# Local attention in two stacked layers: masked quarter of the scores left out, residual a step later, tokens transposed later

**Trace summary.** How to read it: one execution, slowest core, us unless ns; L and a number is a source line. 1 busy time by engine, 2 the same in 40 slices (tenths; PEclk the granted TensorE clock), 3 DMA queues, 4 the chain that set the end, 5 groups by cost and what they waited for, 6 DMA issues and landing times.

```text
span 929.3 us, 29421 instructions
## 1 busy us (share of the span) xinstructions
PE 880.3 (95%) x10794; PEld 757.8 (82%) x10794; DVE 825.9 (89%) x1699; ACT 688.0 (74%) x1521; POOL 625.8 (67%) x632
## 2 busy tenths in 40 slices
PE   5999999999789999999998999798999999998998
PEld 3688788888678888888887999587888888887998
DVE  4699999996899999999997787799999999997785
ACT  2567666766578888888886666597888888887564
POOL 3576777663678777778774444776877777774563
PEclk9999999999899999999999999899999999999999
DMA  6300100000000000000000000100000000000011
GB/s 197 96 3 4 40 4 4 4 2 4 1 2 2 2 2 2 2 2 2 2 2 2 12 2 1 24 2 2 2 2 2 2 2 2 1 2 1 18 32 46
DMA packets 17869, 12.45 MB, mean 13 GB/s; under 512 B 5012, under 2 KB 16192, under 8 KB 17728
## 3 DMA queue, kind: packets, MB, share of 16 engines
q1 hardware_dynamic: 17728, 10.57, 4.0%
HBM read 8.47 MB, written 2.10 MB: 11 GB/s over the span
## 4 chain that ended last, share of the span: by engine, by line
PE 37%; POOL 25%; DVE 20%; issue 13%; ACT 2%; DVEq 1%; SPq 0%; DMA 0%; POOLq 0%; ACTq 0%
POOL rn L1495 24%; DVE ss L1193 7%; PE ps L474 6%; PE ps L718 4%; PE ps L375 4%; DVE prob L1235 4%; PE ps L419 4%; PE ps L702 2%; PE ps L704 2%; PE ps L703 2%; PE ps L365 2%; PE ps L370 2%; DVE y_all L1262 2%; DVE ssc L1201 1%; DVE rot L1217 1%
## 5 line engine op out<-in xcount | busy, mean ns | idle before, releaser
L1495 POOL TENSOR_TENSOR rn<-ssc,nhalf 128x16 f32<-128x16 f32 x64 | 241.9, 3780 | 29.1 <-DVE ssc L1201 28.8
L1486 POOL TENSOR_TENSOR t<-raw,tab 128x512 f32<-128x512 f32 x128 | 163.1, 1297 | 94.4 <-DVE rot L1217 88.9
L860 ACT ACTIVATE raw<-ps 128x1024 f32<-128x1024 f32 x64 | 65.5, 1023 | 35.5 <-PE ps L519 35.4
L1053 DVE TENSOR_REDUCE top<-ps 128x8 f32<-128x1024 f32 x64 | 78.0, 1220 | 14.3 <-PE ps L365 10.5
L517 PE MATMUL ps<-wr,hr 128*128 128x512 f32 x192 | 88.3, 460 | 0.0
L610 PEld LDWEIGHTS ps<-vl,probX 128*64 128x64 f32 x2048 | 64.9, 137 | 24.8 <-issue 20.9
L560 PE MATMUL ps<-ident,rot 128*128 128x128 f32 x512 | 68.1, 277 | 17.0 <-DVE prob L1235 7.6
L761 ACT ACTIVATE probX<-ps 128x1024 f32<-128x1024 f32 x64 | 65.9, 1029 | 24.6 <-PE ps L375 24.3
L560 PEld LDWEIGHTS ps<-ident,rot 128*128 128x128 f32 x512 | 59.4, 142 | 28.3 <-DVE rot L1217 16.9
L1217 DVE TENSOR_TENSOR rot<-t,rn 128x1024 f32<-128x1024 f32 x64 | 78.9, 1232 | 2.9 <-issue 2.9
L1209 DVE TENSOR_TENSOR t<-t 128x1024 f32<-128x1024 f32 x64 | 78.4, 1225 | 3.4 <-POOL t L1486 1.2
(11 more groups left out here) (153 smaller groups left out, 2551.2 us busy)
## 6 DMA issues: line engine op xcount, KB each, us to landing
out_dram<-x_all SPq DMA_DIRECT2D x8, 256.0 KB, 2.3
wqkv<-L_ffn_wqkv_dram SPq DMA_DIRECT2D x2, 768.0 KB, 7.1
w<-L_ffn_w_dram SPq DMA_DIRECT2D x2, 341.0 KB
x_all<-x_dram SPq DMA_DIRECT2D x1, 512.0 KB, 6.1
y_all<-ctx_dram SPq DMA_DIRECT2D x1, 512.0 KB, 7.5
wol<-L_ffn_wo_dram SPq DMA_DIRECT2D x2, 256.0 KB, 4.8
x_all<-x_dram SPq DMA_DIRECT2D x1, 256.0 KB, 3.4
y_all<-ctx_dram SPq DMA_DIRECT2D x1, 256.0 KB, 5.4
```

Of the source, the lines that this page charges most:

```text
L1053: eng.tensor_reduce(top[:, s % 2, 8 * half:8 * half + 8], ps[:, 2 * half:2 * half + 2, :].rearrange("p a (n k) -> p (a n) k", k=128), AX.X ...
L1486: eng.tensor_tensor(w[:, :, :, dst], r[:, :, :, src], bc(tab[:, 1:4:2, dst].unsqueeze(2), [128, 2, HL, H2]), ALU.mult)\
L1495: eng.tensor_tensor(rn[:, b, :], ssc[:, b, :], nhalf[:, :], ALU.pow).then_inc(l_rn.sem, 1)
```

**Timings so far.**

- Time, median of 3: 931.32 us
- Profiled execution, time and span: 931.19 us, 929.3 us
- Busy over the span: PE, DVE, ACT, POOL: 95%, 89%, 74%, 67%
- From 380 to 440 us (first layer's local attention): PE, DVE, ACT, POOL of 60 us: 60.00, 58.97, 52.39, 47.04 us
- From 740 to 800 us (second layer's): the same: 60.00, 59.00, 52.84, 46.90 us
- Granted clock of TensorE in both stretches: 1.00

**Computes.**

```python
def local_attention(q, k, v):           # n = 128 tokens, WINDOW = 64: two windows
    bq = q.reshape(b, h, w, WINDOW, d) * QK_SCALE
    ...                                  # bk, bv: the window before and the own one
    sim = jnp.einsum('bhwid,bhwjd->bhwij', bq, bk)
    mask = (i < j) | (i > j + WINDOW) | (j == -1)
    sim = jnp.where(mask, -jnp.finfo(sim.dtype).max, sim)
    attn = jax.nn.softmax(sim, axis=-1)
    out = jnp.einsum('bhwij,bhwjd->bhwid', attn, bv)
...
x = x + o @ wo
```

**Change tried.** The scores of a head are cut into a late part (64 queries of the second window, all 128 keys) and an early part (64 queries and keys of the first window). Two heads stand on the two halves of the partitions, so that a bank holds 384 columns instead of 512. The masks, maxima, differences, exponentials, transposes and weighted sums follow that layout. VectorE's residual goes a step later, behind squares and clamp. The transpose of the tokens goes behind those of the probabilities and outputs, on TensorE and ScalarE.

```diff
+    W = 64
+    BANKW = CH // 2 * 3 * W
...
+        def late_cols(p):
+            return slice(p * 2 * W, (p + 1) * 2 * W)
+        def early_cols(p):
+            return slice((CH + p) * W, (CH + p + 1) * W)
...
                     for c in range(2):
                         r = slice(DL * c, DL * (c + 1))
-                        for half in range(2):
-                            eng.matmul(ps[64 * half:64 * (half + 1), LB_S + c, :], identb[r, r], bandm[r, half, :],
+                        for a in range(2):
+                            eng.matmul(ps[W * a:W * (a + 1), LB_S + c, 0:BANKW], identb[r, r], bandm[r, :],
                                        start=True, stop=True)
                     for h in range(HL):
                         r, c, i = DL * (h % 2), h % 2, h // 2
+                        p, a = i // 2, i % 2
                         q = qkT[r:r + DL, b, i * 128:(i + 1) * 128]
                         k = qkT[r:r + DL, b, INNER + i * 128:INNER + (i + 1) * 128]
-                        mm = eng.matmul(ps[:, LB_S + c, i * 128:(i + 1) * 128], q, k,
+                        eng.matmul(ps[W * a:W * (a + 1), LB_S + c, late_cols(p)], q[:, W:2 * W], k,
+                                   start=False, stop=True, skip_group_check=True)
+                        mm = eng.matmul(ps[W * a:W * (a + 1), LB_S + c, early_cols(p)], q[:, 0:W], k[:, 0:W],
                                         start=False, stop=True, skip_group_check=True)
...
-                    for h in range(c * CH, (c + 1) * CH):
-                        mm = eng.transpose(ps[:, LB_P[c], (h % CH) * 128:(h % CH + 1) * 128],
-                                           prob[:, s % 2, h, :], ident[:, :])
+                    for p in range(CH // 2):
+                        eng.transpose(ps[:, LB_P[c], p * 128:(p + 1) * 128], prob[:, s % 2, c, late_cols(p)], ident[:, :])
+                        mm = eng.transpose(ps[0:W, LB_P[c], 256 + p * 128:256 + (p + 1) * 128],
+                                           prob[:, s % 2, c, early_cols(p)], ident[:, :])
...
                     for i in range(CH):
-                        for w in (slice(0, 64), slice(64, 128)):
-                            mm = eng.matmul(ps[w, LB_P[c], i * (DL + 1):(i + 1) * (DL + 1)],
-                                            probT[:, c * CH + i, w], vl[:, s % VB, 2 * i + c, :], start=True, stop=True)
+                        w = slice(W * (i % 2), W * (i % 2 + 1))
+                        cols = slice(i * (DL + 1), (i + 1) * (DL + 1))
+                        eng.matmul(ps[0:W, LB_P[c], cols], probT[0:W, c * CH + 2 + i // 2, w],
+                                   vl[0:W, s % VB, 2 * i + c, :], start=True, stop=True)
+                        mm = eng.matmul(ps[W:2 * W, LB_P[c], cols], probT[:, c * CH + i // 2, w],
+                                        vl[:, s % VB, 2 * i + c, :], start=True, stop=True)
...
                     prob_T(1)
-                if active(L_HT):
-                    tokens_T()
-                if active(L_WEIGH):
                     prob_T(0)
                 if active(L_OUT):
                     o_T()
+                if active(L_HT):
+                    tokens_T()
...
-                    for i in range(CH):
-                        h = CH + i
-                        eng.activation(prob[:, b, h, :], ps[:, LB_S + 1, i * 128:(i + 1) * 128], ACT.Exp,
-                                       bias=top[:, b, h:h + 1]).then_inc(l_exp1.sem, 1)
+                    for p in range(CH // 2):
+                        for cols, at in ((late_cols(p), 2 + p), (early_cols(p), 6 + p)):
+                            eng.activation(prob[:, b, 1, cols], ps[:, LB_S + 1, cols], ACT.Exp,
+                                           bias=top[:, b, at:at + 1]).then_inc(l_exp1.sem, 1)
...
-                    eng.tensor_reduce(top[:, b, 0:HL], ps[:, LB_S:LB_S + 2, :].rearrange("p c (h k) -> p (c h) k", k=128),
-                                      AX.X, ALU.max, negate=True).then_inc(l_max.sem, 1)
+                    for at, cols, n in ((0, slice(0, CH * W), 2 * W), (4, slice(CH * W, BANKW), W)):
+                        eng.tensor_reduce(top[:, b, at:at + 4].rearrange("p (c h) -> p c h", c=2),
+                                          ps[:, LB_S:LB_S + 2, cols].rearrange("p c (h k) -> p c h k", k=n),
+                                          AX.X, ALU.max, negate=True).then_inc(l_max.sem, 1)
...
-                    eng.tensor_tensor(prob[:, b, 0:CH, :], ps[:, LB_S, :].rearrange("p (h k) -> p h k", k=128),
-                                      bc(top[:, b, 0:CH].unsqueeze(2), [128, CH, 128]), ALU.add).then_inc(l_sub.sem, 1)
+                    for at, cols, n in ((0, slice(0, CH * W), 2 * W), (4, slice(CH * W, BANKW), W)):
+                        eng.tensor_tensor(prob[:, b, 0, cols].rearrange("p (h k) -> p h k", k=n),
+                                          ps[:, LB_S, cols].rearrange("p (h k) -> p h k", k=n),
+                                          bc(top[:, b, at:at + 2].unsqueeze(2), [128, CH // 2, n]), ALU.add).then_inc(l_sub.sem, 1)
...
                 def residual():
-                    s = t - L_OUT
+                    s = t - L_OUT - 1
...
                 if active(L_ROT):
                     squares()
                     clamp()
+                if active(L_OUT + 1):
+                    residual()
...
                     inv_sums()
                     o_norm()
-                if active(L_OUT):
-                    residual()
```

More of the change, by code:

```diff
@@ L96, in build @@
         shiftm = sb("shiftm", [128, 128])
-        bandm = sb("bandm", [128, 2, CH * 128], bf16)
+        bandm = sb("bandm", [128, BANKW], bf16)
         ropel = sb("ropel", [128, 4, DL])
@@ L150, in build @@
         kT = sb("kT", [128, QKB, SLABS, 128])
-        prob = sb("prob", [128, 2, HL, 128])
+        prob = sb("prob", [128, 2, 2, BANKW])
         qkT = kT[:, :, :, :].rearrange("p (b q) n t -> p b (q n t)", b=2)
@@ L215, in build @@
         l_s, l_pt, l_ptc, l_pv = (signal(n, HL // CH) for n in ("l_s", "l_pt", "l_ptc", "l_pv"))
-        l_max, l_sub, l_rsum, l_o, l_exp0 = (signal(n) for n in ("l_max", "l_sub", "l_rsum", "l_o", "l_exp0"))
+        l_max, l_sub = signal("l_max", 2), signal("l_sub", 2)
+        l_rsum, l_o, l_exp0 = (signal(n) for n in ("l_rsum", "l_o", "l_exp0"))
         l_exp1 = signal("l_exp1", CH)
@@ L247, in build @@
         block = ctx.enter_context(nc.Block())
-        late = [(shiftm[:, :], ins["c_shift"]), (sq[:, 0:256], ins["c_band"]), (ropel[:, :, :], ins["c_ropel"])]
+        late = [(shiftm[:, :], ins["c_shift"]), (sq[:, 0:3 * W], ins["c_band"]), (ropel[:, :, :], ins["c_ropel"])]
         N_CONST, N_MID, N_LATE = 3, 2, len(late)
@@ L351, in _ @@
             mm.then_inc(setup_t, 1)
+            eng.transpose(ps[:, BO, 384:512], ident[:, :], ident[:, :])
             eng.wait_ge(setup_e, 1)
@@ L815, in prepare @@
                     eng.wait_ge(late_in, 16 * N_LATE)
-                    for half in range(2):
-                        eng.activation(bandm[:, half, :].rearrange("p (a b) -> p a b", a=CH),
-                                       bc(sq[:, 128 * half:128 * (half + 1)].unsqueeze(1), [128, CH, 128]), ACT.Copy).then_inc(setup_b, 1)
+                    for cols, of, n in ((slice(0, CH * W), slice(W, 3 * W), 2 * W), (slice(CH * W, BANKW), slice(0, W), W)):
+                        eng.activation(bandm[:, cols].rearrange("p (a b) -> p a b", b=n),
+                                       bc(sq[:, of].unsqueeze(1), [128, CH // 2, n]), ACT.Copy).then_inc(setup_b, 1)
                 eng.wait_ge(w_high, layer + 1)
@@ L899, in exps @@
                     eng.wait_ge(l_sub.sem, after(l_sub, g))
-                    p = prob[:, b, 0:CH, :].rearrange("p a b -> p (a b)")
+                    p = prob[:, b, 0, :]
                     eng.activation(p, p, ACT.Exp).then_inc(l_exp0.sem, 1)
@@ L1561, in constants @@
     band = np.where((i < j) | (i > j + 64), f(-1e30), f(0))
-    band = np.concatenate([np.tile(band[0:64], (2, 1)), np.tile(band[64:128], (2, 1))], axis=1)
+    band = np.tile(np.concatenate([band[0:64, 0:64], band[64:128]], axis=1), (2, 1))
     t = np.arange(T, dtype=f)
```

**Outcome.** Slower: a run takes 20.7% more time than it did.

The changed kernel takes 1123.86 us (median of 4 runs, 1121.23 to 1127.42) against 931.48 us before: a ratio of 1.207, interval 1.2033 to 1.2107. It is 192 us slower.

What follows compares the result with a forecast made beforehand. It took TensorE and the vector loop to be both at their limit at 8.18 us, then TensorE alone: plus 0.75, less 0.05 to 0.25, gives 8.65 to 8.85; about 60 steps add 28 to 40 us. Forecast 957 us, range 912 to 970.

Steps and rivals of the forecast that it cites:

- The direction: Whole kernel: slower, TensorE alone setting a step of 8.65 to 8.85 us; chance of slower by over 0.2%: 0.55.
- the step that was to make it slower, the scores: TensorE's score matmuls: late and early ones queue on one array quarter, about 1.85 us for eight heads, 0.75 us more.
- masks and transposes: TensorE: shorter mask matmuls and narrower transposes of probabilities give back 0.05 to 0.25 us a step.
- The vector loop's new length: VectorE and GpSimd loop: shortened by residual move and smaller subtraction pieces, to about 7.92 us a step.
- moving the residual: VectorE: the residual goes behind the clamp, under the power, and stops holding up the sums of squares by 0.20 us.
- a shorter path through the power: Chain of waits through GpSimd's power, `rot`, subtraction, normalisation, residual and sums of squares: said to take 8.18 us a step.
- The strongest other side, 916 us: Array quarters overlap freely, scores stay within 1.09 us, vector loop's 0.26 us a step arrives: 16 us; faster overall: 0.40.
- about 60 steps: Pipeline steps in the two layers, over which the longer step was to add 28 to 40 us.

**Why the prediction was wrong.**

The prediction was 957 us, with a range of 912 to 970; 1123.86 us were measured, against 931.48 before. The direction (slower, TensorE alone setting the step) came out right by luck: the step that was to make it slower, the scores, made TensorE's work shorter, and another one, left out of the sum, made it much longer. A step here is one pass of the pipeline, 8.18 us before in the steady part of both layers.

- **What was left out: the weighed sum.** In the product of probabilities and values the diff makes eight of the sixteen matmuls of a step half as high (they sum over 64 rows, the others keep 128, in turns), and the sum of the prediction gave them no cost. This is the main cause. The 16 matmuls take 4.12 us a step instead of 1.08, because every one differs in height from the one before it: it neither overlaps with it nor follows without a gap. With that one edit in the kernel before, and nothing else of the change, 931.5 became 1162.7 us; with all 16 at full height in the changed kernel it took 907.2 us, with all at half height 908.3 us (both then add up other numbers than the reference), and with heights grouped, 4 changes a step instead of 16, 981.1 us. A change of height costs about 0.14 us: 12 changes fewer took the 16 matmuls from 4.12 to 2.43 us. The Trainium skill, "TensorEngine Tiling (Array Packing)", Key Properties, says that changing the tiling mode, and not just the tile, drains the TensorE; these runs agree where the height changes, with the 0.14 us as the price here.
- **The scores were mis-costed, with the wrong sign.** I expected 1.85 us instead of 1.09, since a head's late and early matmul share a quarter of the array and would run one behind the other. The trace has 0.88 us: 16 small matmuls on all four quarters overlapped better than 8 on two halves. Together with the masks TensorE gained 0.36 us a step there, where I had charged it, with masks and transposes, 0.50 to 0.70. (8.18 + 0.75 less 0.05 to 0.25 is 8.68 to 8.88 us, not the 8.65 to 8.85 of the prediction, and 8 x 0.22 + 0.11 is 1.87, not 1.85; these slips change nothing.)
- **The vector loop's new length was near by luck, its reason wrong.** I expected 7.92 us a step for VectorE and GpSimd, 0.20 of the 0.26 saved by moving the residual; with the weighed sum at full height a step takes 7.89 us. But most of the saving is VectorE's own work on fewer columns: maxima from 1.21 to 0.94 us and subtraction from 0.60 to 0.53, start to start, less about 0.05 for the clamp and the cosines, make the 0.29 us. The residual still costs VectorE its 0.20 us, and VectorE had next to no idle time before (59.0 of 60 us busy), so that a shorter path through the power could not shorten the step much. Of the 0.27 us of the maxima, 0.06 had been a wait for the power: in the kernel before with alternating heights the multiplication to `rot` starts 1.15 us behind the same maxima in steps where the power had ended 0.7 us or more before. The power on GpSimd is shorter too, 2.90 us instead of 3.81, and it is off the path now; but with 3.81 us it would have ended at 445.81 + 3.81 = 449.62, still 0.07 us ahead of the start of `rot` (an estimate). No run moved the residual alone, so that its share is not measured.
- **The clock was taken as given.** Before, TensorE had its full clock (granted 1.00, 2.4 GHz) in the steady part of both layers. Now it drops to the lower level (0.50, 1.2 GHz) behind some weighed sums, for about 3 us, and such a step takes 12.46 us instead of 10.85. There are 16 such steps, nearly every third, and 16 x 1.6 = 26 of the 192 us. With heights even, and also grouped, the steady part shows 1.00 throughout. No run shows the clock's part by itself.
- **The strongest other side, 916 us,** rested on quarters that overlap freely, so that the scores take no longer than before. They took less, and the kernels with even heights came out at 907 and 908 us. The mix of heights alone kept that gain away.

The sum by the measured terms: 8.18 + 3.04 (weighed sum) - 0.36 (masks and scores) = 10.86 us a step at full clock, 11.39 with a fall of the clock in every third. The prediction counted about 60 steps; 49 had the 8.18 us. They take 11.33 us on average, 154 of the 192 us, and the rest lies in the other 15 steps of the layers, which have the longer weighed sum too.

**What to carry to other kernels.**

When a diff narrows operands, list the rows by columns of every matmul in the loop in program order, and look for neighbours whose height changes. Cutting away the half of an operand that holds only zeros saved nothing (1.07 to 1.08 us for the 16 at either height) and cost 3 us a step as soon as the heights alternated. Keep one height through a stretch, even if zeros are multiplied (the 907 us kernel reads leftovers there; putting zeros in their place is not measured), or group by height. After a change look first at the start-to-start times of the matmuls whose count is the same. On an engine that is already full in 60 of 60 us, every group that the diff touches needs its own line in the sum.

**What the runs showed of the hardware.**

- Fp32 matmuls of 128 x 64 and of 64 x 64 (rows by columns of the array, 65 moving columns) on two column halves both run at 1.07 to 1.08 us for 16; alternating between the two heights they take 4.12 us, 0.26 each.
- A change of width at full height showed no such price: the transposes of the probabilities alternate between 128 and 64 columns in the changed kernel and start 0.11 us apart, as those of before do, which are all 128 wide.
- Four quarters of the array overlap also when two matmuls in a row go to the same quarter: 16 fp32 matmuls of 128 and 64 moving columns, two in a row on each quarter, take 0.88 us, less than 8 of 128 moving columns on two row halves (1.09 us).
- The power on GpSimd takes 3.81 us where VectorE's multiplication with the cosines starts ahead of it, and 2.90 us where it starts first. The trace of before has, in the timeline of the whole core:

```profile
404.49 1.22 DVE L1183 TENSOR_TENSOR t<-raw,tab 128x1024 f32<-128x1024 f32 x1
404.66 3.81 POOL L1495 TENSOR_TENSOR rn<-ssc,nhalf 128x16 f32<-128x16 f32 x1 [0.35 <-DVE ssc L1201]
```

and that of the changed kernel, where the residual stands between clamp and cosines:

```profile
480.79 2.90 POOL L1515 TENSOR_TENSOR rn<-ssc,nhalf 128x16 f32<-128x16 f32 x1 [2.79 <-DVE ssc L1217]
480.83 1.26 DVE L1199 TENSOR_TENSOR t<-raw,tab 128x1024 f32<-128x1024 f32 x1
```

The 3.81 - 2.90 = 0.91 us are most of what was left of the multiplication when the power started (404.49 + 1.22 - 404.66 = 1.05). The longer power goes with the order and not with how busy VectorE is: the kernel before with alternating heights alone, whose VectorE waits 2.5 us in a step for TensorE, keeps its 3.81 us. The Trainium skill, "SBUF — State Buffer", section "SBUF: two separate sides", says of the port pair that VectorE and GpSimd share that, between a VectorE instruction with two SBUF inputs and a GpSimd one that reads SBUF, the one which starts first holds the pair for its whole length and the other is blocked. The first pair of rows agrees; the second does not, as the multiplication starts 0.04 us behind the power and still takes only 1.26 us beside it.
